# Attention of 16 batches: weighted sums with the values as the stationary side, normalised in pairs of tiles

**Trace summary.** One profiled execution on the slowest core, in us unless ns is written; L12 is line 12 of the kernel. 1 busy time (PEld: TensorE's weight loads), 2 busy tenths in 40 slices (PEclk: granted clock), 3 DMA queues, 4 the chain that ended last, 5 costly groups with the idle time before them and its releaser, 6 DMA issues. The chain is left out here.

```text
span 1005.5 us, 16046 instructions; the slowest of 8 cores (996.6 to 1005.5 us)
## 1 busy us (share of the span) xinstructions
PE 776.6 (77%) x5848; PEld 558.5 (56%) x5848; DVE 848.5 (84%) x1480; ACT 544.3 (54%) x798; POOL 454.3 (45%) x287
## 2 busy tenths in 40 slices
PE   2657999999999999983466666645847696799995
PEld 0436888888888888872222222223416384456563
DVE  6887898999999999965999999993758774878886
ACT  5223565665566656531587888973834362334441
POOL 4034887888888888863899500001004102000000
PEclk8675788999999999977698999986978697999998
DMA  8600000000000000004222100000004100011101
GB/s 240 194 4 4 6 7 6 28 28 9 7 7 7 10 7 7 1 1 142 89 73 74 52 1 1 0 1 22 1 3 127 48 1 2 16 49 48 48 17 42
DMA packets 36791, 35.85 MB, mean 36 GB/s; under 512 B 12258, under 2 KB 33124, under 8 KB 36708
## 3 DMA queue, kind: packets, MB, share of 16 engines
q1 hardware_dynamic: 36516, 34.25, 11.2%
q0 software_dynamic: 192, 0.52, 0.2%
HBM read 24.28 MB, written 10.49 MB: 35 GB/s over the span
## 5 line engine op out<-in xcount | busy, mean ns | idle before, releaser
L331 POOL TENSOR_TENSOR first_probs<-first_probs,wide 128x1024 f32<-128x1024 f32 x64 | 150.8, 2356 | 101.6 <-DVE wide L631 101.6
L1007 PE MATMUL psum<-w_gu,ffn_in_h 128*128 128x512 f16 x384 | 98.9, 397 | 61.5 <-ACT ffn_in_h L1091 44.4
L401 PE MATMUL psum<-first_vbd,first_probs_t 128*128 128x34 f32 x1024 | 132.6, 288 | 11.1 <-DVE wide L647 11.0
L401 PEld LDWEIGHTS psum<-first_vbd,first_probs_t 128*128 128x128 f32 x1024 | 130.3, 206 | 17.5 <-issue 17.4
L335 POOL TENSOR_TENSOR first_probs<-first_probs,first_row_max 128x1024 f32<-128x1024 f32 x64 | 120.4, 1901 | 1.8 <-DVE first_row_max L638 1.8
L518 ACT ACTIVATE first_probs<-first_probs 128x1024 f32<-128x1024 f32 x64 | 67.5, 1058 | 83.4 <-POOL first_probs L335 83.4
L1101 ACT ACTIVATE ffn_x<-psum 128x1536 f16<-128x1536 f32 x64 | 94.4, 1476 | 25.0 <-DVE ffn_in_fold L1231 21.9
L1007 PEld LDWEIGHTS psum<-w_gu,ffn_in_h 128*128 128x128 f16 x384 | 33.8, 101 | 118.0 <-ACT ffn_in_h L1091 51.7
L1716 PE MATMUL psum<-res 128*128 128x512 f16 x408 | 96.6, 388 | 1.5 <-DVE wide L2037 1.5
L627 DVE TENSOR_TENSOR first_probs<-psum,first_mask 128x1024 f32<-128x1024 f32 x64 | 77.6, 1212 | 6.9 <-PE psum L379 6.8
L638 DVE TENSOR_REDUCE first_row_max<-first_probs 128x16 f32<-128x1024 f32 x64 | 77.6, 1213 | 4.6 <-POOL first_probs L331 1.3
(11 more groups left out here) (308 smaller groups left out, 1598.4 us busy)
## 6 DMA issues: line engine op xcount, KB each, us to landing
res<-x SPq DMA_DIRECT2D x16, 512.0 KB, 9.9
h_spill<-res SPq DMA_DIRECT2D x32, 256.0 KB, 2.3
res<-expert_cols SPq DMA_DIRECT2D x17, 384.0 KB, 3.1
first_mask<-mask SPq DMA_DIRECT2D x32, 64.0 KB, 2.0
wide<-ctx_T SPq DMA_DIRECT2D x2, 512.0 KB, 8.8
x_spill<-res SPq DMA_DIRECT2D x2, 512.0 KB, 3.4
wide<-x_spill SPq DMA_DIRECT2D x2, 512.0 KB, 6.7
out<-wide SPq DMA_DIRECT2D x8, 128.0 KB, 1.9
```

The lines of the kernel that those rows point to most:

```text
L331: nc.gpsimd.tensor_tensor(v, v, fill[:, t], ALU.add).then_inc(s["filled"], 1)
L401: last = nc.tensor.matmul(ps_v[:, 2 * pair:2 * pair + 2, :].rearrange("p h c -> p (h c)"), probs_t[:, t, a], vbd[:, tile // TPB, pair], st ...
L1007: last = nc.tensor.matmul(g.psum[:, 3 * j + b, :], h16[:, n % 2, k, j, :], w_gu[:, 0, k, S * b:S * (b + 1)], start=(k == 0), stop=(k == KC ...
```

**Timings so far.**

| | us |
|---|---|
| time, median of 3 runs (lowest, highest) | 1006.6 (1006.03, 1006.96) |
| the profiled execution: its time, its span on the slowest core | 1007.27, 1005.5 |
| spans of the 8 cores | 996.6 to 1005.5 |
| VectorE busy over the span | 848.5 (84%) |
| TensorE busy over the span | 776.6 (77%) |
| GpSimd busy over the span | 454.3 (45%) |
| a product of heads by reciprocals, L647, 128x256 from PSUM (mean) | 0.42 |
| a subtraction for low parts, L709, 128x512 from PSUM (mean) | 0.68 |
| the transposes of the heads, L449, four in one step | 0.60 |
| weighing the values, L401, sixteen records for one tile | 1.9 |

**Reference program.**

```python
q = split_heads(layernorm(x) @ Wq + bq)          # 16 heads of 16
k = split_heads(ctx @ Wk + bk)                   # 64 keys per batch
v = split_heads(ctx @ Wv + bv)
score = einsum('bhqd,bhkd->bhqk', q, k) / sqrt(16) * mask
score = where(score == 0, -1e9, score)
align = softmax(score, axis=-1)
x = x + merge_heads(einsum('bhqk,bhkd->bhqd', align, v)) @ Wo + bo
```

**Patch.** The weighted sums swap sides. A block of two heads' values (128 keys of the pair x 32 columns) is stationary, the turned probabilities of both tiles (256 columns) move. Four pairs write to four groups of 32 partitions of a bank, so the heads come out turned. The same products with a block of ones give the sums, repeated over the 16 rows of each head. The transposes back fall away; VectorE takes a reciprocal of the whole bank (128x512) once per step, and one product of 128x512. The diff also rearranges what lies ahead of the steps and its share in them: GpSimd no longer spreads keys, ScalarE does this in pieces inside the steps (VectorE for the low parts of the first two batches); ScalarE instead of VectorE stores the values; the scale of the keys moves into the exponent; values are made in four groups of four batches; more statistics of x are taken within the steps; loads and the order inside a step are changed.

```diff
-    SCALE = 0.25 / WS
+    SCALE = 0.25 / (WS * WS)
-    LOADS = (0, 1, 4, 8, 12, 16)
-    SPREAD_AT = (SC + 3, SC + 5)
+    LOADS = (0, 1, 2, 4, 6, 10, 16)
     HALF = B // 2
-    STATS = (slice(0, TPB), slice(TPB, 4 * TPB), slice(4 * TPB, NT))
-    BN_AT = {2: 9, 3: 9, 4: 10, 5: 10, 6: 10}
+    VB = 4
+    EARLY = 2
+    STATS = (slice(0, 2 * TPB), slice(2 * TPB, 6 * TPB), slice(6 * TPB, NT))
+    BN_AT = {2: 4, 3: 4, 4: 8, 5: 7, 6: 7, 7: 7, 8: 7, 9: 6, 10: 6}
+    SPREAD_MID = tuple(range(SC, SC + 2 * KC))
+    SPREAD_LATE = tuple(range(SC + 2 * KC, SC + 6 * KC))
...
-    heads_out = late.take(F32, 2, PAIR, D)
+    heads_out = late.take(F32, 2, KC, COLS)
...
-    k_raw = spare.take(F32, 2, HALF * KEYS)
+    inverse = spare.take(F32, KC, COLS)
...
-        vbd = st.sb("vbd", [P, B, PAIRS, 2 * VC], F32)
+        vbd = st.sb("vbd", [P, B, PAIRS, 2 * HD], F32)
+        ones_pair = st.sb("ones_pair", [P, 2 * HD], F32)
...
-        ps_v = ps[:, 5, 0:PAIRS * 2 * VC].rearrange("p (h c) -> p h c", c=VC)
-        ps_o = ps[:, 6, :].rearrange("p (k n) -> p k n", k=KC)
+        ps_o = ps[:, 5, :].rearrange("p (k n) -> p k n", k=KC)
+        ps_d = ps[:, 6, :].rearrange("p (k n) -> p k n", k=KC)
...
-                for h in range(KC):
-                    spread(0, h)
                 pool.wait_ge(loaded["bias"], 16)
-                for n in range(N + SC):
-                    if n in SPREAD_AT:
-                        spread(1, SPREAD_AT.index(n))
-                    if live(n, SC):
-                        u = n - SC
-                        for t in range(PAIR):
...
+                for n in range(SC, N + SC):
+                    u = n - SC
...
-                def weigh(u, t):
-                    tile = PAIR * u + t
-                    pe.wait_ge(s["p_t_out"], 2 * tile + 2)
-                    if tile:
-                        pe.wait_ge(s["heads"], tile)
-                    for a in range(PAIRS):
-                        pair = PAIR_AT[a]
-                        last = nc.tensor.matmul(ps_v[:, 2 * pair:2 * pair + 2, :].rearrange("p h c -> p (h c)"),
-                                                probs_t[:, t, a], vbd[:, tile // TPB, pair], start=True, stop=True)
+                def weigh(u):
+                    pe.wait_ge(s["p_t_out"], 2 * PAIR * (u + 1))
+                    if u:
+                        pe.wait_ge(s["heads"], u)
+                    else:
+                        pe.wait_ge(s["v_stored"], B // VB)
+                    for m in range(KC):
+                        for bank in (ps_d, ps_o):
+                            for j in range(PAIRS // KC):
+                                pair, rows = PAIRS // KC * m + j, slice(2 * HD * j, 2 * HD * (j + 1))
+                                left = ones_pair[:, :] if bank is ps_d else vbd[:, PAIR * u // TPB, pair]
+                                last = nc.tensor.matmul(bank[rows, m, :], left, probs_t[:, :, PAIR_AT.index(pair), :], start=True, stop=True)
                     last.then_inc(s["av"], 1)
...
-                        pe.wait_ge(s["ctx_lo"], 2)
-                        keys(1, 0)
-                        keys(1, 1)
-                        pe.wait_ge(s["w_lo"], 3)
-                        pe.wait_ge(s["value_bias"], 2)
-                    if 2 <= n < SC:
-                        for b in range(HALF * (n - 2), HALF * (n - 1)):
-                            values(b)
                         pe.wait_ge(s["q_lo"], u + 1)
-                        if u in (0, N // 2):
-                            pe.wait_ge(s["kbd_hi"], KC * (1 + (u >= N // 2)))
-                            pe.wait_ge(s["kbd_lo"], KC * (1 + (u >= N // 2)))
+                        if u == 0:
+                            pe.wait_ge(s["kbd"], KC)
+                            pe.wait_ge(s["kbd_early_lo"], KC)
+                        if u == EARLY * TPB // PAIR:
+                            pe.wait_ge(s["kbd"], 3 * KC)
...
                         turn(n - PT, 0)
-                    if live(n, OT):
-                        u = n - OT
-                        pe.wait_ge(s["heads"], PAIR * (u + 1))
-                        if u:
-                            pe.wait_ge(s["o_lo"], u)
-                        for t in range(PAIR):
-                            for k in range(KC):
-                                last = nc.tensor.transpose(ps_o[:, k, P * t:P * (t + 1)], heads_out[:, u % 2, t, P * k:P * (k + 1)], g.ident32[:, :])
-                        last.then_inc(s["o_t"], 1)
...
+                    if n == 2:
+                        pe.wait_ge(s["w_lo"], 3)
+                        pe.wait_ge(s["value_bias"], 2)
+                        values(0)
+                    if n == 3:
+                        pe.wait_ge(s["ctx_lo"], 2)
+                        keys(1, 0)
+                        keys(1, 1)
+                        values(1)
+                    if n == SC:
+                        pe.wait_ge(s["k_lo"], 2 * KC)
+                        values(2)
+                        values(3)
                     if live(n, PT):
-                        weigh(n - PT, 1)
+                        weigh(n - PT)
 
             @block.scalar
...
+                def spread(part, h, batches, heads):
+                    for head in heads:
+                        last = nc.scalar.activation(kbd[:, part, batches, h, head, :],
+                                                    k_parts[:, part, h].rearrange("p (b k) -> p b k", k=KEYS)[:, batches], ACT.Copy,
                                                     scale=g.head_col[:, head:head + 1])
-                    last.then_inc(s["kbd_hi"], 1)
+                    last.then_inc(s["kbd"], 1)
+
+                def store_values(v):
+                    act.wait_ge(s["v_product"], v + 1)
+                    for e in range(2):
+                        out = vbd[:, VB * v:VB * (v + 1), :, HD * e:HD * (e + 1)]
+                        last = nc.scalar.activation(out, ps[:, v_bank[v], :].rearrange("p (b a d) -> p b a d", b=VB, d=HD), ACT.Copy,
+                                                    scale=parity[:, e:e + 1])
+                    last.then_inc(s["v_stored"], 1)
...
+                    if live(n, OT):
+                        u = n - OT
+                        act.wait_ge(s["heads"], u + 1)
+                        if u >= 2:
+                            act.wait_ge(s["projected"], u - 1)
...
+                    if n == 2:
+                        split(3)
+                        act.wait_ge(s["cleared"], 8)
+                        store_values(0)
+                    if n == 3:
+                        keys(1)
+                        store_values(1)
+                    if n == SC:
+                        store_values(2)
+                        store_values(3)
+                    if n in SPREAD_MID:
+                        part, h = divmod(SPREAD_MID.index(n), KC)
+                        act.wait_ge(s["k_lo"], KC)
+                        spread(part, h, slice(EARLY, HALF), range(HPG))
+                    if n in SPREAD_LATE:
+                        piece = SPREAD_LATE.index(n)
+                        if piece == 0:
+                            act.wait_ge(s["k_hi"], 2 * KC)
+                            act.wait_ge(s["k_lo"], 2 * KC)
+                        spread(piece // 4, piece // 2 % 2, slice(HALF, B), range(2 * (piece % 2), 2 * (piece % 2) + 2))
...
-                        n = KC * c + h
-                        dve.wait_ge(s["k_hi"], n + 1)
-                        nc.vector.tensor_scalar(k_raw[:, h], ps[:, k_bank[c][h], :], 1.0 / WS, key_bias[:, h:h + 1], ALU.mult,
-                                                ALU.add).then_inc(s["k_lo"], 1)
-                        dve.wait_ge(s["k_lo"], 2 * n + 1)
-                        nc.vector.tensor_tensor(k_parts[:, 1, h, key_cols(c)], k_raw[:, h], k_parts[:, 0, h, key_cols(c)],
-                                                ALU.subtract).then_inc(s["k_lo"], 1)
-
-                def values(b):
-                    dve.wait_ge(s["v_product"], b + 1)
-                    out = vbd[:, b].rearrange("p a (e c) -> p a e c", e=2)[:, :, :, 0:HD]
-                    kept = parity[:, :].unsqueeze(1).unsqueeze(3).to_broadcast([P, PAIRS, 2, HD])
-                    nc.vector.tensor_tensor(out, bc(ps[:, v_bank[b % 4], 0:PAIRS * HD].rearrange("p (a d) -> p a d", d=HD), 2, 2), kept,
-                                            ALU.mult).then_inc(s["v_stored"], 1)
+                        dve.wait_ge(s["k_hi"], KC * c + h + 1)
+                        nc.vector.scalar_tensor_tensor(k_parts[:, 1, h, key_cols(c)], ps[:, k_bank[c][h], :], key_bias[:, h:h + 1],
+                                                       k_parts[:, 0, h, key_cols(c)], ALU.add, ALU.subtract).then_inc(s["k_lo"], 1)
 
...
-                def normalise(u, t):
-                    tile = PAIR * u + t
-                    dve.wait_ge(s["av"], tile + 1)
```

(178 more changed lines are left out.)

76 lines of the change are left out of this document (11 added, 65 removed).

**Estimate beforehand.** VectorE was taken to bound the steps: +87 us from reciprocals less products, -26 us given back (-7 front, -10 idle room, -9 shorter waits), +61 in sum. Predicted 1068 us, range 1036 to 1096.

**Outcome.** New time over old: 1.0699, so slower.

| | before | after |
|---|---|---|
| time, median, us (lowest, highest) | 1006.66 (1006.03, 1006.96) | 1076.83 (1076.55, 1077.46) |
| span of the slowest core, us | 1005.5 | 1074.8 |
| spans of the 8 cores, us | 996.6 to 1005.5 | 1068.5 to 1074.8 |

The changed kernel takes 1.0699 times as long (95% interval 1.068 to 1.0717), 70.2 us more.

The account below looks back on a forecast made before the run.

Parts of the forecast that it names:

- VectorE is the bound: In the 32 steps of the first attention at full clock, VectorE sets the pace, busy 48.93 of 50 us.
- The price of the reciprocal: VectorE's reciprocal in each step is priced by the element, 6.3 ns for each further one: 3.4 us for 512 columns.
- the opposite case: Kernel gets faster, about 985 us: a reciprocal reading 512 columns of PSUM costs only 0.7 us; faster was given 4%.
- TensorE's products overlap: In each step, TensorE's 16 f32 products of 256 columns overlap in four column groups and stay in the room freed.
- the rival: 32 products of 0.26 us in a step don't overlap, making TensorE the bound at about 1100 us; no chance given.
- The front: Ahead of the first mask VectorE loses work and GpSimd's key spreading goes: mask 18 us earlier, about 11 us returning in steps.
- Room in VectorE: From 100 to 150 us, at clock 0.81, VectorE's idle room takes about 10 us of the longer reciprocals.
- shorter waits beside GpSimd: VectorE waits less beside a less loaded GpSimd, whose spreading of the keys goes: -9 us.
- longer reciprocals less the shorter products: On VectorE, reciprocals add 2.9 us a step and one product replacing two saves 0.2: +87 us over 32 steps.
- statistics in the steps, with what finishes them: Of the 18 us gained before the first mask, about 11 us of statistics come back inside the steps.

**Why the direction and the range were right, and one term was not.**

**Main cause.** The change cost 70 us because the sums of the probabilities no longer lay in 16 columns but repeated over 512, and VectorE's reciprocal is priced by the column: 0.25 us for 16, 3.35 us for 512, once in each of 32 steps in place of two of the small ones, on the engine that bounded them. With a plain copy of 0.68 us in place of that one operation the kernel took 991.4 us instead of 1076.8; with a reciprocal over half of the columns 1035.7. The Trainium skill (VectorE: DVE Perf Modes, "First, the fixed hardware budget") states that the reciprocal runs as an iterated divide in that engine's pipe; the traces agree in kind: 512 columns cost 3.35 us and a copy of as many 0.68.

- **VectorE is the bound.** The prediction started from VectorE at 48.93 of 50 us in the steady steps. That held: after the change 49.62, and with the copy a step became shorter by just what the operation did, 2.67 us.
- **The price of the reciprocal.** Worked out as 3.4 us from three smaller ones; it is 3.35. This term carried the forecast. The idea on which the opposite case rested, that 512 columns from PSUM would cost 0.7 us as for other operations, is what the trace excludes.
- **TensorE's products overlap.** They did. In the last steps, at the full clock, 16 products of 256 columns in f32 (32 records) took 1.9 us, where the sums of two tiles had taken 3.9; the rival, 32 products of 0.26 us one after another, would need 8.3. Little needed the relief: from 200 to 250 us TensorE went from 48.1 to 34.1 busy us of 50, and its wait for VectorE came to 3.4 us in many steps. With the copy in place of the reciprocal the kernel took 991.4 us, against 996.6 with the old weighing behind the same front (0.985 and 0.990 of before, with intervals that just touch): freed of that price the new weighing is worth about 5 us. In the profiled executions it gains in the first ten steps (141.2 against 151.0 us), where TensorE's mean granted clock was 0.87 and 0.83; the steady steps are longer with it, 11.47 against 11.2.
- **The front.** Forecast: first mask 18 us earlier. It came 22.5 us earlier, part of which went back into the steps: 28 statistics left the front (44 to 16) where 18 had been counted. With the weighing of before behind the new front the kernel took 996.6 us, 10 less than before.
- **Room in VectorE.** The prediction let about 10 us of the longer reciprocals vanish in VectorE's idle time at a low clock of TensorE. In all its idle time shrank by 9.6 us, but only half of that lay where it was looked for: 4.5 us in the first ten steps (19.0 to 14.4), 4.6 at the end of the attention. That this term came out right in size is luck in part.
- **The step that failed: shorter waits beside GpSimd, put at -9 us.** It counted what would go and not what would come. In two steps of the kernel before, the first fill had taken 3.24 and 4.46 us beside GpSimd's spreading of keys, which takes 4.06 us; with the spreading moved to ScalarE both take 0.69, which gives 6.3 us. But what counts is what GpSimd does while VectorE makes a fill. Its step ended later against VectorE's, and in 21 of the 32 steps the addition of the bias came to lie under the first fill, which went from 0.69 to 1.09 us in most of them; that costs 9.1 us. All fills together went from 65.7 to 68.6 busy us: the term was +3 and not -9. With that addition moved into GpSimd's idle gap the kernel took 10.7 us less. The Trainium skill (SBUF — State Buffer, "Who interferes with whom") states that a VectorE operation in a two-port mode and a GpSimd operation exclude each other for the whole of one of them. The trace agrees in this, that a fill that started beside an operation of GpSimd ended 0.55 us behind the end of that one, whether this made it 1.09, 1.24 or 4.46 us long. Alone a fill of 1024 columns takes 0.69 us where a mask of as many takes 1.21, which fits a faster mode but does not show which. The longer of the two fills, in the kernel before:

```profile
138.13 4.06 POOL L317 TENSOR_TENSOR wide<-first_k_parts,head_mask 128x2048 f16<-128x2048 f16 x1
138.29 4.46 DVE L631 TENSOR_SCALAR wide<-first_probs 128x1024 f32<-128x1024 f32 x1
```

The account with the measured terms, on the slowest core's span:

| term | forecast, us | measured, us |
|---|---|---|
| longer reciprocals less the shorter products | +87 | +91.3 - 5.1 = +86.2 |
| first mask earlier | -18 | -22.5 |
| statistics in the steps, with what finishes them | +11 | +12.2 |
| room in VectorE's idle time | -10 | -9.6 |
| fills beside GpSimd | -9 | +2.9 |
| sum | +61 | +69.2 |

The statistics are what is left of VectorE's 101.3 busy us more; the other rows are read from the traces. So the one wrong term, 12 us off, was covered in part by a front that gave 4.5 us more than forecast, which is luck: forecast +61, measured +70.

**What to carry to other kernels.**

Before a layout spreads a small vector of sums over a whole bank, price every operation that will now run on the spread form, by the shapes already in the profile: two or three rows of one operation at different widths give its price per column. Take the reciprocal on the compact form where the layout has one. Relief for an engine at 96% is worth little while another stands at 98%; here it was 5 us beside 85 lost. And an operation of GpSimd is cheap or dear by its place: put it where VectorE is in an operation that does not slow, as the reciprocal, which kept its 3.34 us with an addition of GpSimd beside it.

**What the runs showed of the hardware that was not expected.**

Stretches of the changed kernel: the products of one step in the middle, those of the last step, the time before the first, and the products of another step in the middle. The columns are the stretch, its length, busy us (and instructions) of TensorE, its weight loads, VectorE, ScalarE and GpSimd, the granted clock, the DMA share and GB/s.

```profile
309.80:313.20 3.40, 3.36 (x32) 1.61 (x32) 3.40 (x5) 1.75 (x4) 2.30 (x2) 0.51 0.02 5
519.60:521.60 2.00, 1.92 (x33) 1.19 (x34) 1.35 (x3) 0.58 (x1) 0.00 (x0) 1.00 0.00 0
300.00:309.80 9.80, 5.89 (x58) 4.92 (x56) 9.70 (x10) 4.26 (x9) 6.87 (x4) 0.99 0.03 7
352.70:354.70 2.00, 2.00 (x36) 1.22 (x38) 2.00 (x3) 1.70 (x4) 0.96 (x1) 1.00 0.02 4
```

The products of one step with the bias addition moved:

```profile
304.20:306.30 2.10, 2.01 (x36) 1.27 (x38) 2.10 (x3) 1.81 (x4) 0.95 (x1) 1.00 0.04 8
```

After a wait of 3.44 us for VectorE, TensorE was granted 0.51, about its lower level of 1.2 GHz, and the 32 records took 3.4 us; at 1.00 (2.4 GHz) they took 1.9. It was not so in every step: behind waits of 3.4 us the products got between 0.50 and 1.00 (1.00 at 352.7 us), and with the bias addition moved the waits were 3.0 to 3.1 us and the products got 1.00 in eight steps one after another, later 0.83 falling to 0.63. The length of the wait alone does not settle it, and what does stays open. The low clock cost nothing at 309.8 us, as VectorE was busy through the whole of that stretch.

GpSimd's two subtractions of the maximum took 4.14 us a step in the changed kernel and 3.76 both before and with the old weighing put back. Only the first of the two is longer, 2.28 us against 1.90. In the changed kernel a subtraction of VectorE with both inputs in SBUF (L698, 310.73 to 311.41) lies beside its start; before, that one read PSUM. The Trainium skill (SBUF — State Buffer, "Who interferes with whom") states that such an operation contends with GpSimd's reads. That this is the cause of the longer subtraction was not tried.

```profile
310.90 2.28 POOL L328 TENSOR_TENSOR first_probs<-first_probs,first_row_max 128x1024 f32<-128x1024 f32 x1 [2.76 <-DVE first_row_max L643]
```
